# Decoder layer on one core: leftover keys of all heads in one tile a half, and feed-forward begun ahead of the conditional

**Trace summary.** The page is one execution under the profiler, slowest core; times in us unless marked ns, Lnnn a source line. Parts: engine busy times, 40 slices in busy tenths (PEclk is TensorE's granted clock), DMA queues, the critical chain, the costliest instruction groups (busy, mean ns, idle before and its releaser), DMA issues.

```text
span 932.4 us, 15399 instructions
## 1 busy us (share of the span) xinstructions
PE 853.3 (92%) x5897; PEld 198.4 (21%) x5897; DVE 774.1 (83%) x1022; ACT 816.4 (88%) x906; POOL 89.4 (10%) x154
## 2 busy tenths in 40 slices
PE   6898889999999999999899989999999999999996
PEld 3622111112111111111112211111111111113442
DVE  6988767593899999999977599999989999963866
ACT  3688879999999999999999999999999999992322
POOL 4812030000000000000000000000000000000000
PEclk9989989999999999999999999999999999999999
DMA  7843242631312323232301112322333232403050
GB/s 256 125 115 98 54 121 75 221 131 55 92 64 65 104 63 106 73 102 68 107 20 57 57 59 89 90 82 82 93 86 92 77 99 66 155 2 96 0 125 22
DMA packets 25963, 82.57 MB, mean 89 GB/s; under 512 B 7656, under 2 KB 12120, under 8 KB 23788
## 3 DMA queue, kind: packets, MB, share of 16 engines
q0 software_dynamic: 10512, 45.23, 17.2%
q1 hardware_dynamic: 14366, 32.89, 12.7%
q10 hardware_dynamic: 1008, 3.41, 1.0%
HBM read 68.36 MB, written 11.38 MB: 86 GB/s over the span
## 4 chain that ended last, share of the span: by engine, by line
PE 44%; ACT 26%; DVE 16%; issue 10%; DMA 2%; POOL 1%; SPq 0%; ACTq 0%; DVEq 0%; POOLq 0%
ACT ring L343 25%; PE ps L315 18%; PE ps L286 15%; PE ps L1195 5%; DVE lane L359 2%; PE ps L1209 2%; DVE region_q L350 2%; DMA region_q<-sscr_self 1%; DVE bound_queries L359 1%; DVE ring L370 1%; DVE lane L357 1%; POOL region_q L552 1%; PE ps L435 1%; DVE region_q L354 1%; DVE region_q L353 1%
## 5 line engine op out<-in xcount | busy, mean ns | idle before, releaser
L343 ACT ACTIVATE ring<-ps 128x1024 f32<-128x1024 f32 (+1 forms) x838 | 771.7, 1050 | 24.0 <-PE ps L286 22.6
L315 PE MATMUL ps<-ring,vx_cross 128*9 128x512 f32 x3032 | 397.9, 597 | 0.6 <-ACT ring L343 0.5
L286 PE MATMUL ps<-region_q,region_k 52*128 52x512 bf16 x1632 | 291.5, 386 | 44.0 <-ACT ring L343 14.9
L286 PEld LDWEIGHTS ps<-region_q,region_k 52*128 52x128 bf16 x1632 | 69.7, 93 | 465.9 <-ACT ring L343 416.4
L359 DVE SCALAR_TENSOR_TENSOR lane<-lane,region_q 128x1024 f32<-128x1024 f32 x117 | 143.3, 1225 | 4.0
L350 DVE TENSOR_SCALAR region_q<-ps 128x1024 int32<-128x1024 f32 x58 | 70.9, 1222 | 38.5 <-PE ps L286 38.4
L359 DVE SCALAR_TENSOR_TENSOR bound_queries<-bound_queries,region_q 128x1024 f32<-128x1024 f32 x57 | 69.8, 1225 | 2.0
L1290 ACT ACTIVATE ring<-ps 128x512 f32<-128x512 f32 (+1 forms) x28 | 16.7, 597 | 61.8 <-PE ps L1195 61.7
L315 PEld LDWEIGHTS ps<-ring,vx_cross 128*9 128x9 f32 x3032 | 45.2, 88 | 105.9 <-issue 81.0
L1195 PE MATMUL ps<-xT,region_m 128*128 128x512 f32 (+1 forms) x112 | 54.3, 611 | 2.1 <-issue 2.1
L315 PE MATMUL ps<-ring,vx_self 128*9 128x512 f32 (+3 forms) x384 | 42.2, 528 | 10.0 <-DVE ring L370 6.3
(11 more groups left out here) (204 smaller groups left out, 534.1 us busy)
## 6 DMA issues: line engine op xcount, KB each, us to landing
kst_self<-in_mask POOLq DMA_DIRECT2D x32, 400.5 KB, 4.6
yn<-in_mask POOLq DMA_DIRECT2D x24, 400.5 KB, 4.7
region_k<-kscr_cross SPq DMA_DIRECT2D x30, 306.0 KB
region_k<-kscr_cross SPq DMA_DIRECT2D x30, 204.0 KB
kscr_cross<-region_k POOLq DMA_DIRECT2D x24, 204.0 KB, 3.3
kTscr<-region_m POOLq DMA_DIRECT2D x1, 3264.0 KB, 12.1
region_m<-in_mask POOLq DMA_DIRECT2D x1, 3202.0 KB, 19.3
yn<-in_mask POOLq DMA_DIRECT2D x8, 398.5 KB, 4.3
```

The lines of the kernel that those rows point to most:

```text
L286: last = pe.matmul(ps[:, 2 * (k % SLOTS) + a, at:at + m], key_stack(n, step.unit, step.pair, rows, kt), qs[rows, step.pair, q0:q0 + m], st ...
L315: ins = pe.matmul(ps[row:row + VW, pl.banks[step.unit], q0 - step.x * BANK:BANK], held, weights, start=kt == 0 if pl.causal else k == firs ...
L343: act.activation(out, banks, ACT.Exp).then_inc(sem(n + "_exped"), 1)
```

**Old kernel.**

| | before |
|---|---|
| time, median of 3 (lowest to highest) | 933.02 us (930.99 to 934.38) |
| the profiled execution: time, span | 934.18 us, 932.4 us |
| busy in the span: PE, ScalarE (ACT), VectorE (DVE) | 92%, 88%, 83% |
| chain of waits, by engine | PE 44%, ACT 26%, DVE 16%, issue 10% |
| ScalarE's exponentials (L343), self and cross | 838, 771.7 us busy |
| score matmuls (L286), value matmuls of cross (L315) | 1632 and 3032 records |
| mean granted TensorE clock | 0.985 |

**Computes.**

```python
x = layernorm(x + self_attention(x))                      # causal
s = einsum('bhqd,bhkd->bhqk', q, k) / sqrt(8)             # q: 1024 rows, k: 6404 rows, 16 heads
x = layernorm(x + (softmax(s + mask * -1e9) @ v) @ Wo.T + bo)
h = silu(x @ W1[e]) * (x @ W2[e])                         # 8 experts of 176, weighted by the top-2 router
y = sum_e w[:, e] * (h @ W3[e]) + (silu(x @ Ws1) * (x @ Ws2)) @ Ws3
x = layernorm(x + y)
```

**Patch.** The steps of a unit are the 50 whole tiles alone. The four leftover keys of all 16 heads, of one pass over the 1024 queries in two halves, become one tile of 16 x 4 padded to 16 x 8 = 128 rows: its scores are one f32 matmul against all heads' queries and one bf16 matmul that adds the shift, its exponential is one ScalarE operation of 128 x 512 a half with the mask as bias, and its values are two f32 matmuls in each unit, at step 22. VectorE prepares keys and values of that tile during self-attention. The table of lent steps is new (57 in all). TensorE's first three feed-forward units are issued ahead of the conditional.

```diff
-SHARED_TILES = range(8, 51, 12)
+SHARED_TILES = range(8, WHOLE, 12)        # WHOLE = 6404 // 128 = 50, LEFT = 128 // 16 = 8
 EVENLY = (3, 16, 28, 41)
-SHARED_AT = {0: (12, 24), 1: (2, 13, 24, 35), 2: (34, 46), 3: (6, 18, 29, 41), 7: (2, 13, 24, 35), 8: (5, 49), 9: (9, 20, 31, 42),
-             15: (2, 13, 24, 35)}
+SHARED_AT = {0: (10, 28), 1: (2, 13, 24, 35), 2: (33, 44), 7: (4, 15, 28, 38), 8: (9, 48), 9: (7, 20, 31, 42), 15: (6, 17, 28)}
...
-        tiles = [kt for kt in range(NC_) if kt not in lent]
+        tiles = [kt for kt in range(WHOLE) if kt not in lent]
...
+        left_rows = yn[0:LEFT, 1, :]
+        left_weights = lambda x: qT["cross"][:, half(x)]
+        def left_keys_dve(dve, ch):
+            heads = bass.AP(hblk, 0, [[H, P], [1, H], [0, LEFT]])
+            ch.link(dve.tensor_tensor(left_k[:, :, :], bass.AP(region_m, WHOLE * P, [[LP, P], [0, H], [1, LEFT]]), heads, ALU.mult))
+            ch.link(dve.tensor_copy(left_heads[:, :], hsel[0:H, :]))
+            ch.link(dve.tensor_copy(left_rows.rearrange("p (h i) -> p h i", i=LEFT), bass.AP(ident, 0, [[P, LEFT], [0, H], [1, LEFT]])))
+        def left_values_dve(dve, ch):
+            dve.wait_ge(sem("v_bias_out"), 1)
+            ch.link(dve.tensor_tensor(left_v[:, :, :], ps[:, AUX, D:D + H * VW].rearrange("p (h c) -> p h c", c=VW),
+                                      bass.AP(hblk, 0, [[H, P], [1, H], [0, VW]]), ALU.mult))
+        def left_scores_pe(pe, x):
+            pe.wait_ge(sem("cross_ranged"), 2 * x + 2)
+            pe.matmul(ps[:, AUX, :], left_k[:, :, :].rearrange("p h i -> p (h i)"), qT["cross"][:, half(x)], start=True, stop=False)
+            pe.matmul(ps[:, AUX, :], left_heads[:, :], shift[:, half(x)], start=False, stop=True).then_inc(sem("left_scored"), 1)
+        def left_exponential(act, x):
+            act.wait_ge(sem("left_scored"), x + 1)
+            act.activation(left_weights(x), ps[:, AUX, :], ACT.Exp, bias=left_mask[:, :]).then_inc(sem("left_exped"), 1)
+        def left_values_pe(pe, u):
+            x, pair = divmod(u, PAIRS)
+            pe.wait_ge(sem("left_exped"), x + 1)
+            for a in range(2):
+                pe.matmul(ps[32 * a:32 * a + VW, CROSS.banks[u], :], left_v[:, 2 * pair + a, :], left_weights(x),
+                          start=False, stop=False, skip_group_check=True)
...
             def cross_sums(u):
-                if u == 1:
-                    pe.wait_ge(sem("cross_ranged"), 2)
-                if u == 3:
-                    pe.wait_ge(sem("cross_ranged"), 4)
+                if u in (1, 3):
+                    pe.wait_ge(sem("left_exped"), u // 2 + 1)
...
+            def left(k):
+                if k == CROSS.start[0] + 6:
+                    left_scores_pe(pe, 0)
+                if k == CROSS.start[2] + 38:
+                    left_scores_pe(pe, 1)
+                for u, start in enumerate(CROSS.start):
+                    if k == start + 22:
+                        left_values_pe(pe, u)
...
-                if k == CROSS.start[-1] + 26:
+                if k == CROSS.start[-1] + 31:      # the flag's matmul
...
+            pe.wait_ge(sem("ld_ffn"), 48)
+            for i in range(EARLY):                 # EARLY = 3
+                hidden(i)
             with pe.If(failed[0]):
...
-            pe.wait_ge(sem("ld_ffn"), 48)
-            hidden(0)
-            hidden(1)
             for i in range(2, len(UNITS) + 2):
-                if i < len(UNITS):
+                if EARLY <= i < len(UNITS):
                     hidden(i)
...
             for k in CROSS.acts:
+                if k == CROSS.start[0] + 9:
+                    left_exponential(act, 0)
+                if k == CROSS.start[2] + 43:
+                    left_exponential(act, 1)
```

More of the change, by code:

```diff
@@ L27 @@
 LP = NC_ * P
+WHOLE = LC // P
+LEFT = P // H
+assert 0 < LC - WHOLE * P <= LEFT
 CH = [(c, min(BANK, LP - c)) for c in range(0, LP, BANK)]
@@ L204, in build @@
         hsel = sb("hsel", [32 + H, P])
+        left_heads = sb("left_heads", [H, P], BF16)
+        left_k = sb("left_k", [P, H, LEFT])
+        left_v = sb("left_v", [P, H, VW])
+        left_mask = sb("left_mask", [P, 1])
         kp_self = spare[:, 0:3 * T // 2].bitcast(BF16).rearrange("p (i n) -> p i n", i=3)
@@ L391, in load_self_keys, with load_keys @@
                         row += HD
-        def load_keys(eng, u, lo=0, hi=LP, done="cross_k_loaded"):
+        def load_keys(eng, u, lo=0, hi=WHOLE * P, done="cross_k_loaded"):
             for a in range(2):
@@ L522, in queries_sp_self @@
             sp.wait_ge(sem("self_q_stored"), 48)
-            sp.wait_ge(sem("q_cleared"), 2)
+            sp.wait_ge(sem("filled"), 2)
             sp.wait_ge(sem("self_shift_stored"), 16)
@@ L646, in add_bias @@
             ch.link(dve.tensor_tensor(rows, rows, bass.AP(brow[n], 0, [[D, P], [0, QT // HALVES], [1, D]]), ALU.add))
+        left_rows = yn[0:LEFT, 1, :]
[4 more added lines that the diff above has]
+            ch.link(dve.tensor_copy(left_heads[:, :], hsel[0:H, :]))
+            ch.link(dve.tensor_copy(left_rows.rearrange("p (h i) -> p h i", i=LEFT),
+                                    bass.AP(ident, 0, [[P, LEFT], [0, H], [1, LEFT]])))
+        def left_values_dve(dve, ch):
[15 more added lines that the diff above has]
+                          start=False, stop=False, skip_group_check=True)
         def value_bias_dve(dve, ch):
@@ L654, in value_bias_pe @@
             pe.wait_ge(sem("v_bias"), 1)
-            pe.matmul(ps[:, AUX, 0:D], yn[:, 0, :], w["o2"][:, :], start=True, stop=True).then_inc(sem("v_bias_out"), 1)
+            pe.matmul(ps[:, AUX, 0:D], yn[:, 0, :], w["o2"][:, :], start=True, stop=True)
+            pe.matmul(ps[:, AUX, D:D + H * VW], left_rows, vx["cross"][0:LEFT, :, WHOLE, :], start=True, stop=True)\
+                .then_inc(sem("v_bias_out"), 1)
         def add_value_bias(dve):
@@ L831, in build @@
         UNITS = [(j, x) for x in range(HALVES) for j in FORDER]
+        EARLY = 3
         FIRST_HALF = UNITS.index((FORDER[-1], 0))
@@ L969, in _ @@
                 r = STACK * a + 32
-                pool.memset(region_q[r:r + 32, 0:PAIRS * T // 2], ONES_PAIR).then_inc(sem("q_cleared"), 1)
-            pool.wait_ge(sem("q_cleared"), 2)
+                pool.memset(region_q[r:r + 32, 0:PAIRS * T // 2], ONES_PAIR).then_inc(sem("filled"), 1)
             for i, n in enumerate(("self", "cross")):
-                if i:
-                    pool.wait_ge(sem("v_ones"), i)
-                pool.memset(vx[n][:, :, :, HD:VW], 1.0).then_inc(sem("v_ones"), 1)
+                pool.wait_ge(sem("filled"), 2 + i)
+                pool.memset(vx[n][:, :, :, HD:VW], 1.0).then_inc(sem("filled"), 1)
             ld(mk[:, :], A["mask"][0, :].rearrange("(p j) -> p j", p=P), "ld_mk")
             queries_sp_self(pool)
+            ld(left_mask[:, :], bass.AP(A["mask"].tensor, WHOLE * P, [[0, H], [1, LEFT], [1, 1]]), "ld_late")
             ld(xn[:, :, :], A["x"][0].rearrange("(t p) c -> p t c", p=P), "ld_late")
@@ L999, in _ @@
                 pool.wait_ge(sem(f"k_stored{b}"), 48 * PAIRS // 2)
-            load_keys(pool, 0, FIRST_TILES * P, LP, "cross_k_late")
+            load_keys(pool, 0, FIRST_TILES * P, WHOLE * P, "cross_k_late")
             pool.wait_ge(sem("cross_k_late"), 16 * NTERM)
@@ L1043, in _ @@
                     pe.wait_ge(sem("self_q_ready"), 1)
-                    pe.transpose(ps[0:H, 0, 0:P], hblk[:, :], ident[:, :]).then_inc(sem("hsel_turned"), 1)
+                    pe.transpose(ps[0:H, 0, 0:P], hblk[:, :], ident[:, :]).then_inc(sem("self_bounds"), 1)
                 pe.wait_ge(sem(f"ld_ctx{i // LOADED}"), 16)
@@ L1060, in _ @@
             pe.wait_ge(sem("self_v_ready"), 1)
-            pe.wait_ge(sem("v_ones"), 2)
+            pe.wait_ge(sem("filled"), 4)
             pe.wait_ge(sem("self_shift"), 1)
@@ L1082, in first_half @@
                 if k == 8:
-                    pe.wait_ge(sem("ld_late"), 16 * 9)
+                    pe.wait_ge(sem("ld_late"), 16 * 10)
                     pe.wait_ge(sem("self_evicted"), 4)
@@ L1148, in first_outputs @@
                     turn_weights_pe(pe, "cross", 0, AUX, 0)
+            def left(k):
[6 more added lines that the diff above has]
+                        left_values_pe(pe, u)
             def between(k):
+                left(k)
                 second_half(k)
                 first_outputs(k)
-                if k == CROSS.start[-1] + 26:
+                if k == CROSS.start[-1] + 31:
                     pe.wait_ge(sem("goods_summed"), 2)
@@ L1165, in _, with hidden @@
             attend(pe, CROSS, cross_ready, cross_sums, between_and_flag)
+            pe.wait_ge(sem("ld_ffn"), 48)
+            def hidden(i, done="hidden"):
+                j, x = UNITS[i]
+                c, m = FCH[j]
+                if i >= 3:
+                    pe.wait_ge(sem("gated"), i - 2)
+                if i in (0, FIRST_HALF + 1):
+                    pe.wait_ge(sem("cross_xT"), x + 1)
```

(19 more changed lines are left out.)

**Estimate beforehand.** The prediction took ScalarE to set the pace in cross-attention (99.90 us of 100 busy). It summed -12.6 + 3 - 1.5 - 2.5 + 0.5 = -13.1 us, so 920 us, 8 in 10 within 914 to 927.

**Effect.** New time over old: 0.988, so faster.

The changed kernel takes 920.97 us (median of 5, 920.3 to 925.51) for 933.02 before: a ratio of 0.988, 95% interval 0.9859 to 0.9902, 12.05 us less.

The account below looks back on a forecast made before the run.

Parts of the forecast that it names:

- 15 exponentials at 0.92 us less two of half the size, -12.6 us: In cross-attention ScalarE loses 15 exponentials (13.8 us) and gains two of 128x512 (1.2 us): -12.6 us on the path.
- TensorE gains little and makes ScalarE wait, +3 us: In cross-attention leftover values cost about the removed step; the insertion at step 22 can make ScalarE wait: +3 us allowed.
- The rival, that TensorE is the true limit: In cross-attention leftover matmuls give back the removed steps and closer lent steps stall TensorE: 936 us; chance of slower 0.08.
- VectorE's collision in unit 0, -1.5 us: In unit 0 TensorE waited for VectorE at the second lent step; moving it to position 28 frees 1 to 2 us.
- VectorE's work still fits, with no price for the rest of the table: VectorE's work per cross-attention unit stays while the unit falls from about 43.4 to 42.5 us; under 2 us spare.
- The early feed-forward, -2.5 us: At the tail, beginning the feed-forward three units early fills TensorE's 2.12 us idle gap ahead of it: -2.5 us.
- Small VectorE operations in self-attention, +0.5 us: The small VectorE operations the change adds in self-attention were to add about 0.5 us.

**Why the prediction was right in its sum, and which of its terms missed.**

The main cause of the 12 us is that ScalarE, which sets the pace of cross-attention, has 15 exponentials of 128 x 1024 fewer. Taking one exponential twice in each of the 16 units cost 15.0 us, 0.94 us each, so ScalarE had no slack. Between its first cross exponential and the table load behind the last, the trace of before has 712.95 us, and a trace of the changed loop (feed-forward put back behind the conditional) 701.32 us: 11.6 us less. (The changed kernel's own trace has 704.45 us, with the granted clock at 0.50 near the start of cross-attention.) Two smaller parts nearly balance: the earlier feed-forward brought 3.4 us, and cross-attention starts some 2 us later.

The prediction gave 920 us (914 to 927), and 920.97 were measured. Term by term:

- *15 exponentials at 0.92 us less two of half the size, -12.6 us.* Right. In those two traces, that stretch less ScalarE's idle times in it fell from 704.9 to 692.3 us, 12.6 us. (By busy times of the whole kernel, 771.7 to 758.8 us and 0.68 and 0.71 us for the two new ones, it is 11.5 us.)
- *TensorE gains little and makes ScalarE wait, +3 us.* The first half is true, as the leftover values of a unit take 1.03 us where a batch of two steps takes 1.04. The charge was wrong: without these matmuls the kernel took 920.51 us, 0.5 us less, within the spread. TensorE's 94% busy, from which the spare share was read, does not measure its room. The rival, that TensorE is the true limit, falls with the same run, which would then have saved 15 us.
- *VectorE's collision in unit 0, -1.5 us.* Not borne out. TensorE did wait for VectorE there, and it stood on the chain, but ScalarE's timeline of before has no idle of 0.6 us or more between 126 and 460 us, and the idle times in the first sixteenth of cross-attention add up to 1.1 us. With unit 0's old places alone the kernel took 922.56 us (920.47 to 924.35), which decides nothing; the cross-attention of its trace is 0.2 to 0.6 us longer than in two traces with the new ones.
- *VectorE's work still fits, with no price for the rest of the table.* This missed the largest side effect. The same work in a unit some 0.9 us shorter fits only with the lent steps placed anew: with the old table the kernel took 925.93 us, 5.0 us more, and ScalarE idled 14.4 us in cross-attention for 9.1. The old places of units 7 and 15 alone, 11 steps apart, cost 2.6 us. Eleven steps with one lent are ten exponentials of ScalarE, about 9.3 us. A lent step takes VectorE 8.9 us, and with a mask check or an eviction behind it the lent steps about unit 7 began 9.8 to 10.7 us apart. So TensorE came to wait for VectorE to take the scores, and ScalarE for TensorE. The new table does not look like the source of the gain; it kept the shorter units from giving back 5 us. It doesn't fit better than the old table fitted the old loop, where ScalarE idled 8.1 us in cross-attention. (The old loop with the new table was not tried.)

  Another piece of work at a fixed step was not moved. In the trace of the changed loop (feed-forward put back) ScalarE's longest pause in cross-attention, 1.96 us, is where TensorE waits for VectorE ahead of the output projection of the first half of the queries. The same pause takes 2.11 us in the changed kernel; before, it was 0.18 us:

```profile
500.99 1.16 PE L605 MATMUL ps<-w_o,xT 128*128 128x128 f32 x8 [0.79 <-DVE xT L600]
...
502.57 1.94 ACT L349 ACTIVATE ring<-ps 128x1024 f32<-128x1024 f32 x2 [1.96 <-PE ps L292]
```

- *The early feed-forward, -2.5 us.* Right in kind, too small. Put back behind the conditional it cost 3.4 us. Besides the 2.1 us gap there was the clock: behind the gap the granted clock was 0.68 and 0.82 and the first twelve records took 7.08 us; without it, it was 1.00 and they took 5.42. The prediction priced the gap and little more.
- *Small VectorE operations in self-attention, +0.5 us.* Too small. Cross-attention's first exponential came at 127.2 to 127.8 us in all six traces of edited kernels, for 125.54 before: about 2 us. VectorE's queue shows the added operations ahead of the work that TensorE waits for:

```profile
67.94 0.28 DVE L660 TENSOR_TENSOR left_k<-region_m,hblk 128x128 f32<-128x128 f32 x1
68.26 0.21 DVE L661 CAST left_heads<-hsel 16x128 bf16<-16x128 f32 x1
68.51 0.22 DVE L662 COPY yn<-ident 8x128 f32<-8x128 f32 x1
...
73.86 0.15 DVE L1442 TENSOR_SCALAR left_mask<-left_mask 128x1 f32<-128x1 f32 x1
...
77.32 0.30 DVE L667 TENSOR_TENSOR left_v<-ps,hblk 128x144 f32<-128x144 f32 x1
```

  That is 1.16 us, more with the gaps between them. The other part is the clock in the output projection of the first half. Before:

```profile
85.00:89.00 4.00, 4.00 (x36) 1.47 (x32) 2.58 (x12) 2.13 (x3) 1.22 (x3) 1.00 0.61 153
```

  and with the changed loop (feed-forward put back), where the granted clock was 0.57 (0.50 to 0.67 in the traces of all six edited kernels) and ScalarE did one exponential for three:

```profile
85.00:89.00 4.00, 4.00 (x20) 1.97 (x20) 1.91 (x10) 0.62 (x1) 2.11 (x4) 0.57 0.61 130
```

  The 2 us are read from traces; moving these operations was not tried, nor was the small matmul that the change adds there for the leftover values, so how much of the clock's part is theirs stays open.

By stages the forecast was +0.5 us ahead of cross-attention, -11.1 in it and -2.5 behind it; the traces show about +2 (the edited kernels), -11.6 (changed loop with the feed-forward put back) and -4.5 (the changed kernel). That the sum came within 1 us is in part luck, as the misses nearly cancelled: the 3 us for TensorE that were not needed against unit 0's 1.5 that did not come and 1 us more of ScalarE's idle time, and the start of cross-attention, later than forecast, against the better tail. (The traces come to -14.0 us and the medians to -12.05; the traced execution of before was 1.2 us above its median.)

**What to carry to other kernels.**

A mostly padded tile cost a full step on the engine that sets the pace, so leftovers of many units are worth one shared tile even where TensorE saves nothing by it; add one operation to the supposed limit and take one from its rival, and the two runs tell which is which. When a loop gets shorter, the work that rides beside it at fixed places must be placed anew, or it gives part of the gain back. A gap ahead of a burst of matmuls can cost more than the gap: here 2.1 to 2.2 us of it cost 3.4 us, with the granted clock lower behind it.

**What the runs showed of the hardware.**

After a TensorE gap of 2.21 us with the feed-forward behind the conditional, the granted clock was 0.50, the 1.2 GHz level, from 832.6 to 836 us, and 1.00, the 2.4 GHz level, from 836 us on:

```profile
832.60:836.00 3.40, 3.33 (x4) 1.51 (x5) 0.00 (x0) 0.00 (x0) 0.48 (x1) 0.50 0.41 97
836.00:839.50 3.50, 3.50 (x9) 1.41 (x8) 1.38 (x2) 1.19 (x2) 0.00 (x0) 1.00 0.84 205
```

The same kernel code can meet the lower level at different places in different executions. From 130 to 140 us the granted clock was 0.50 in the profiled execution of the changed kernel and 1.00 in that of the kernel with only its feed-forward put back, whose code up to there is the same; ScalarE began cross-attention at 129.87 us in the one and 127.79 in the other. The Trainium skill, TensorE: Matmul & The Clock Gate, Part 1, says that the array runs at one of these two levels by how busy it has been, and that the number of slow matmuls varies from run to run; both agree with these traces.

Two f32 value matmuls alone (four records) took 1.03 us, a batch of four (eight records) 1.04 us: the second pair was nearly free. In this kernel each of the four writes its own quarter of the PSUM partitions; that this is the reason was not tried.
